# Attention in a decoder layer: values of four heads in one batch, scores behind the transposes

**Profiler page.** The page is one execution under the profiler, slowest core; times in us unless marked ns, Lnnn a source line. Parts: engine busy times, 40 slices in busy tenths (PEclk is TensorE's granted clock), DMA queues, the critical chain, the costliest instruction groups (busy, mean ns, idle before and its releaser), DMA issues.

```text
span 946.1 us, 22082 instructions
## 1 busy us (share of the span) xinstructions
PE 777.6 (82%) x8502; PEld 547.9 (58%) x8502; DVE 576.2 (61%) x1556; ACT 476.5 (50%) x1296; POOL 137.2 (15%) x239
## 2 busy tenths in 40 slices
PE   4577176898989999789999989999668999999464
PEld 2354043565666666456676666677455777777343
DVE  4334014867858777466767758885385677777222
ACT  2143032766757677456767667774015655655000
POOL 2104000011110112021011110100060012212233
PEclk9889579999999999799999999999799999999687
DMA  9837948047465776897567564521638001000232
GB/s 298 302 134 133 182 145 272 22 117 218 134 200 160 209 218 183 155 200 228 171 205 212 160 195 143 168 59 36 238 89 312 12 36 44 27 31 23 98 97 69
DMA packets 108774, 140.29 MB, mean 148 GB/s; under 512 B 8332, under 2 KB 98093, under 8 KB 107776
## 3 DMA queue, kind: packets, MB, share of 16 engines
q1 hardware_dynamic: 100224, 115.13, 39.0%
q0 software_dynamic: 8448, 23.76, 11.3%
HBM read 81.68 MB, written 59.66 MB: 149 GB/s over the span
## 4 chain that ended last, share of the span: by engine, by line
PE 59%; DVE 9%; issue 5%; DMA 5%; ACT 2%; POOL 1%; POOLq 0%; SPq 0%; DVEq 0%; ACTq 0%
PE ps L1406 11%; PE ps L1448 9%; PE ps L1598 7%; PE ps L1426 7%; PE ps L1564 7%; PE ps L1395 7%; PE ps L1298 3%; DVE far L987 3%; DMA bias<-rel 2%; PE ps L1580 2%; DMA xin<-slots 2%; DVE pT L1004 2%; PE ps L1466 1%; PE ps L1676 1%; ACT rel_out L734 1%
## 5 line engine op out<-in xcount | busy, mean ns | idle before, releaser
L784 ACT ACTIVATE prob<-ps,low 128x384 f32<-128x384 f32 (+7 forms) x256 | 190.9, 751 | 45.9 <-DVE low L991 44.5
L1406 PE MATMUL ps<-idf,prob 128*128 128x128 f32 x1152 | 172.8, 278 | 14.5 <-DVE pT L1004 12.2
L1406 PEld LDWEIGHTS ps<-idf,prob 128*128 128x128 f32 x1152 | 134.0, 143 | 54.3 <-issue 42.7
L797 ACT COPY bandT<-ps 128x384 f32<-128x384 f32 (+2 forms) x192 | 87.3, 455 | 70.9 <-PE ps L1406 68.8
L586 POOL DMA_DIRECT2D q<-qparts x96 | 53.5, 565 | 459.0 <-PE ps L1395 430.0
L987 DVE TENSOR_REDUCE far<-ps 128x1 f32<-128x640 f32 (+4 forms) x160 | 88.9, 556 | 48.6 <-PE ps L1395 32.6
L1395 PE MATMUL ps<-k,q 96*128 96x512 bf16 (+3 forms) x384 | 106.8, 337 | 7.4 <-ACT prob L784 5.9
L991 DVE CUSTOM_DVE_ANT_0 ps<-ps,bias,far 128x384 f32<-128x384 f32 x160 | 100.1, 626 | 5.7
L1448 PE MATMUL ps<-bandT,pvt 128*64 128x64 f32 x2688 | 93.9, 226 | 9.1 <-issue 6.0
L1448 PEld LDWEIGHTS ps<-bandT,pvt 128*64 128x64 f32 x2688 | 85.6, 140 | 20.1 <-issue 19.5
L848 ACT ACTIVATE xp<-ps,xlow 128x77 f32<-128x77 f32 x256 | 78.8, 361 | 31.6 <-DVE xlow L1113 31.6
(11 more groups left out here) (161 smaller groups left out, 1035.4 us busy)
## 6 DMA issues: line engine op xcount, KB each, us to landing
bias<-rel SPq DMA_DIRECT2D x48, 768.0 KB, 6.6
rel<-rel_out SPq DMA_DIRECT2D x56, 512.0 KB, 3.8
q<-qparts POOLq DMA_DIRECT2D x96, 64.0 KB, 4.1
slots<-blank SPq DMA_DIRECT2D x1, 4112.0 KB, 14.4
xin<-slots SPq DMA_DIRECT2D x8, 514.0 KB, 3.5
rel<-border POOLq DMA_DIRECT2D x1, 4096.0 KB, 21.0
bias<-rel SPq DMA_DIRECT2D x8, 512.0 KB, 5.2
pvt<-pvrows POOLq DMA_DIRECT2D x3, 1024.0 KB, 7.4
```

The costliest lines, as they stand in the source:

```text
L784: nc.scalar.activation(probs_of(n, 0, (i + 1) * P), score(n), ACT.Exp, bias=low[:, h % 4:h % 4 + 1], scale=-1.0).then_inc(s_exp, 1)
L797: ins = nc.scalar.copy(to, ps[:, T_BANK + 1, (a - k0) * P:(z - k0) * P].rearrange("p (k n) -> p k n", n=P))
L1406: mm = pe.transpose(ps[:, T_BANK + bank, (kb - k0) * P:(kb - k0 + 1) * P], probs_of(n, kb * P, (kb + 1) * P), idf[:, :])
```

**Timings so far.**

| what | value |
| --- | --- |
| median of 3 executions | 955.88 us (954.8 to 959.63) |
| profiled execution | 948.1 us, span 946.1 us |
| PE (TensorE matmul) busy | 777.6 us, 82% |
| PEld (TensorE weight load) busy | 547.9 us, 58% |
| DVE (VectorE) busy | 576.2 us, 61% |
| ACT (ScalarE) busy | 476.5 us, 50% |
| transposes, L1406 | 172.8 us busy, 14.5 us idle before them |
| value matmuls, L1426 | 7% of the chain that ended last |
| granted TensorE clock | 0.933 of full speed |

**Reference program.**

```python
Q, K, V = (proj(Wq), proj(Wk), proj(Wv))            # 16 heads of 16
scores = jnp.einsum('bhqd,bhkd->bhqk', Q, K) / SCALE
scores = scores + jnp.einsum('bhqd,qkd->bhqk', Q, pek[idx]) / SCALE
scores = jnp.where(causal[None, None], scores, -jnp.inf)
attn = jax.nn.softmax(scores, axis=-1)
out = jnp.einsum('bhqk,bhkd->bhqd', attn, V)
out = out + jnp.einsum('bhqk,qkd->bhqd', attn, pev[idx])
out = out.transpose(0, 2, 1, 3).reshape(b, s, D) @ Wo.T
```

**Patch.** Three things are done. The value matmuls of a quad are issued as one batch behind the transposes of the next quad's first head. The scores that stood just before a head's transposes are issued just behind the transposes of the head before it. Of the copies out of the transposes, those of bank 0 go to ScalarE for every fourth head where i is 5 or more; the waits for free places in SBUF are made once for each quad and engine. The relative scores, the relative values, their places and all arithmetic are the same.

```diff
--- before.py
+++ after.py
@@ -298,6 +298,16 @@
                     before = uses[bank_][-1] if uses[bank_] else GROUPS
                     uses[bank_].append(before + (bank_ in [bank for bank, _, _ in banks_of(i_, h_)]))
 
+        def turned_by_act(st, h, bank):
+
+            return bank == 1 or (STEPS[st][1] >= 5 and h % 4 == 3)
+
+        def first_of_quad(st, h, by_act):
+
+            mine = [h_ for h_ in range(h - h % 4, h + 1)
+                    if any(turned_by_act(st, h_, bank) == by_act for bank, _, _ in banks_of(STEPS[st][1], h_))]
+            return mine[0] == h
+
         def transposed(st, h, k0, k1):
 
             i = STEPS[st][1]
@@ -786,17 +796,18 @@
 
             def copy_t(st, h):
 
+                waited = False
                 for bank, k0, k1 in banks_of(STEPS[st][1], h):
-                    if bank == 1:
-                        act.wait_ge(s_t[1], uses[1][st * HEADS + h])
-
-                        act.wait_ge(s_av, st * QUADS + h // 4 + 1)
-
-                        act.wait_ge(s_rv, 4 * st + 4)
+                    if turned_by_act(st, h, bank):
+                        if not waited and first_of_quad(st, h, True):
+                            act.wait_ge(s_av, st * QUADS + h // 4 + 1)
+                            act.wait_ge(s_rv, 4 * st + 4)
+                            waited = True
+                        act.wait_ge(s_t[bank], uses[bank][st * HEADS + h])
                         for to, a, z in transposed(st, h, k0, k1):
-                            ins = nc.scalar.copy(to, ps[:, T_BANK + 1, (a - k0) * P:(z - k0) * P].rearrange(
+                            ins = nc.scalar.copy(to, ps[:, T_BANK + bank, (a - k0) * P:(z - k0) * P].rearrange(
                                 "p (k n) -> p k n", n=P))
-                        ins.then_inc(s_tc[1], 1)
+                        ins.then_inc(s_tc[bank], 1)
 
             def copy_out(st):
 
@@ -994,12 +1005,11 @@
             def copy_t(st, h):
 
                 for bank, k0, k1 in banks_of(STEPS[st][1], h):
-                    if bank == 0:
+                    if not turned_by_act(st, h, bank):
+                        if first_of_quad(st, h, False):
+                            dve.wait_ge(s_av, st * QUADS + h // 4 + 1)
+                            dve.wait_ge(s_rv, 4 * st + 4)
                         dve.wait_ge(s_t[0], uses[0][st * HEADS + h])
-
-                        dve.wait_ge(s_av, st * QUADS + h // 4 + 1)
-
-                        dve.wait_ge(s_rv, 4 * st + 4)
                         for to, a, z in transposed(st, h, k0, k1):
                             ins = nc.vector.tensor_copy(to, ps[:, T_BANK, (a - k0) * P:(z - k0) * P].rearrange(
                                 "p (k n) -> p k n", n=P))
@@ -1412,21 +1422,18 @@
                 pe.wait_ge(s_oc, st + 1)
                 pe.matmul(ps[:, O_BANK, :], zb[:, 0:P], zb[:, :], start=True, stop=False, skip_group_check=True)
 
-            def values(st, c, k0, k1):
-
-                if k0 == k1:
-                    return
+            def values(st, c):
+
                 b, i = STEPS[st]
                 for bank in range(2):
                     pe.wait_ge(s_tc[bank], uses[bank][st * HEADS + 4 * c + 3])
-                for kb in range(k0, k1):
+                for kb in range(i + 1):
                     for k in range(4):
                         h = 4 * c + k
                         probs = pT[:, c % 2, k, kb, :] if kb < i - 2 else bandT[:, st % 2, kb + 2 - i, h, :]
                         mm = pe.matmul(ps[32 * k:32 * k + VW, O_BANK, c * P:(c + 1) * P],
                                        values_of(b, kb, h), probs, start=False, stop=False, skip_group_check=True)
-                if k1 == i + 1:
-                    mm.then_inc(s_av, 1)
+                mm.then_inc(s_av, 1)
 
             def rel_values(st, g):
 
@@ -1475,14 +1482,13 @@
                 mm.then_inc(s_of, 1)
 
             pe.wait_ge(s_z, 1)
-            for n in issued_at(-1):
+            for n in issued_at(-1) + issued_at(0):
                 scores(n)
             for st in range(LAST + 1):
-                blocks = STEPS[st][1] + 1
                 for h in range(HEADS):
-                    for n in issued_at(st * HEADS + h):
+                    transposes(st, h)
+                    for n in issued_at(st * HEADS + h + 1):
                         scores(n)
-                    transposes(st, h)
                     if h in PAIR_AT and st < LAST:
                         rel_scores(st + 1, PAIR_AT.index(h))
                     if h in QUARTER_AT and st > 0:
@@ -1491,18 +1497,14 @@
                         fold_values(st - 2)
                     if h == 1 and st > 1:
                         turn_back(st - 2)
-                    c, k = h // 4, h % 4
-                    if h in (0, 1) and st > 0:
-                        last = STEPS[st - 1][1] + 1
-
-                        values(st - 1, QUADS - 1, last * h // 2, last * (h + 1) // 2)
-                    if c > 0:
+                    if h == 0 and st > 0:
+                        values(st - 1, QUADS - 1)
+                    if h % 4 == 0 and h > 0:
                         if h == 4:
                             zero_out(st)
-
-                        values(st, c - 1, blocks * k // 4, blocks * (k + 1) // 4)
+                        values(st, h // 4 - 1)
             fold_values(LAST - 1)
-            values(LAST, QUADS - 1, 0, STEPS[LAST][1] + 1)
+            values(LAST, QUADS - 1)
             turn_back(LAST - 1)
             for g in range(4):
                 rel_values(LAST, g)

```

**After the run.** The kernel now needs 3.6% more time.

The kernel with the change takes 990.93 us (median of 4 runs, 988.93 to 994.82); the kernel before took 956.97 us beside it. The ratio is 1.0359, with a 95% interval of 1.0315 to 1.0402: 34 us slower, where 947 us was forecast.

What follows compares the result with a forecast made beforehand. The prediction took TensorE to bound the wide query steps, where most attention time lies. From 955.9 us it took 16 us for fewer value groups and added 7 us for longer waits: 947 us, range 935 to 959.

Steps and rivals of the forecast that it cites:

- The saving of 16 us by fewer groups: Value matmuls in attention: batches save 122 groups at 0.13 us each, 16 us off the kernel.
- TensorE sets the end there, so this lies on the path.: Wide query steps: TensorE, busy 29.07 and 28.55 of 30 us, bounds them, so the 16 us shortens the kernel.
- Scores issued early were to feed VectorE through the batch.: Scores behind the transposes reach VectorE before relative values and batch, so VectorE and ScalarE work through a batch; no size given.
- The growth of the waits, put at 7 us: TensorE's waits for the exponential and VectorE's copies, 17.6 us in all, grow by an estimated 7 us.
- The way to the slower side that the prediction named: Wide steps, i of 5 to 7: 72 heads without values lose 0.3 us more each, 22 us, giving 962 us; slower: 0.16.
- nothing but scores: In three of four heads, only scores stand between one head's transposes and the next, so TensorE's waits should grow; no separate size.

**Why the prediction was wrong.**

The change costs 34 us, and two causes that add up were found. The batch of values alone made the kernel 2.1% slower (977.97 us), the scores behind the transposes alone 1.7% (971.07 us), the copies given to ScalarE nothing (954.20 us).

**The saving of 16 us by fewer groups was real and bought nothing.** The prediction counted 122 groups of value matmuls less at 0.13 us each. With the batch alone, the busy time of the value matmuls fell from 103.5 to 85.1 us, 0.15 us a group. But TensorE's idle time within attention rose from 41.5 to 86.9 us, as this line for the batch alone shows (length of the window, then PE busy):

```profile
164.90:693.00 528.10, 441.19 (x7088) 338.49 (x7104) 360.73 (x990) 327.10 (x632) 53.28 (x96) 0.97 0.53 153
```

**The step that failed: "TensorE sets the end there, so this lies on the path."** It was read from busy shares of 95% and more over windows of 30 us. Such a share does not say that the other engines have room. In a round with i = 5 (from one head's transposes to the next head's) VectorE's two minima and copy take 1.68 us from the first start to the last end. TensorE had transposes, scores and, in most heads, relative scores and a quarter of the values: both were through at about the same time. That VectorE was on the path too is shown by the kernel before with nothing changed but a shorter far minimum on VectorE (the minimum over the keys ahead of the last three blocks, cut to 4 columns of 128 to 640): 932.81 us, ratio 0.9741. TensorE was the busiest engine there, yet 23 us went with work taken from VectorE.

**The main cause of the batch's part: a quarter of the values between two heads had been free in many rounds, and the batch is paid in full.** With i = 5 the round from head 7 to head 8 takes 2.03 us with 16 value matmuls in it (the kernel before) and 2.03 us without them (the batch alone). There TensorE has 1.37 us of work and then stands idle for 0.67 us, until VectorE has copied the last transposes out. The path that fills the round leads from scores, issued 0.34 us ahead of the transposes, over VectorE's two minima to its copy, which stands behind them in the queue, and from there to the next transposes. It is longer than the work of either engine, because VectorE has run dry under the relative values or the batch before it and can start only with the scores. Where two rounds without filler follow each other (heads 10 and 11), the second takes 1.60 us, VectorE's own pace from one far minimum to the next. Over the steps with i of 4 to 7, the four rounds in sixteen that hold a batch grew by 29.5 us together, and the twelve others gave back 11.6. In all, TensorE's wait for VectorE's copies grew from 12.2 us in 23 pieces to 42.9 us in 72, which is two thirds of its 45 us of new idle time.

Two runs bear that out. Giving ScalarE 24 of VectorE's copies, one in four where i is 5 or more, cut this wait to 34.1 us. Cutting the far minimum cut it to 14.9 us, and the batch's cost in the steps with i of 4 to 7 from 17.9 to 7.4 us.

What stays open is the rest, and it is large. With the far minimum cut, the batch still cost 15.6 us in all, where an account by VectorE's pace alone had expected none; 6.9 us of it lie in steps with i under 4. And with the copy ahead of the later head's minimum (and the early scores) the rounds without values fell to 1.29 us where i is 5, TensorE's wait for the copies was 8.9 us, and still the batch cost 2% (1.0188 against 0.9983). So the path above is the cause in the wide steps of the queues as they were; another order of the queues moved the waits and did not end them, and what sets the cost then is not shown. The granted clock over attention was 0.97 with the change and 0.98 before; 1% of 450 us of TensorE work would be 4.5 us at most, an estimate, and it wasn't tried by itself.

**Scores issued early were to feed VectorE through the batch.** They did not. The order was changed on TensorE alone, and the queues of the others kept the old one. ScalarE took the copy of the relative scores before the exponential, and TensorE now issued those relative scores behind the scores, which wait for the exponential of the head before: a ring of 2.20 us for one head. VectorE took the pick of the relative values before the next minimum, so scores that were ready lay idle until TensorE had gone through the relative values: VectorE stood still for 87.2 us before picks, where the kernel before had 51.0 us. Putting the exponential ahead of the copy brought 971.07 to 964.78 us; putting the minimum ahead of the pick as well brought it to 952.63 us, no slower than the kernel before. So this part of the cost goes away when the three queues agree: it is their mismatch. One rival was not tried, that the new order of the two queues gains something by itself and so hides a cost of the early scores.

The Trainium skill, "PSUM — Partial Sum Buffer", section "Engine vs sequencer instructions", says that the queues of ScalarE and VectorE are strictly first in, first out. The traces agree: the minimum of finished scores waited 1.93 us behind a pick. The Trainium skill, "Perfetto Trace Analysis", section "Matmul Optimizations", advises matmuls back to back in batches, because the engine scales its power with its use. Here one such batch made the kernel 2.1% slower, and the granted clock over attention did not rise (0.98 before, 0.97 with the batch alone); the measurement decides.

**The growth of the waits, put at 7 us, was the mis-sized term.** It was bounded by half of the waits that the old trace showed, 17.6 us. Nothing ties new waits to old ones: the old ones were small because the rounds were balanced. With the change the waits of scores for the exponential and of transposes for VectorE's copy came to 31.9 and 19.7 us, 33.5 us more than before, and TensorE's whole idle time in attention grew by 51 us. The way to the slower side that the prediction named, heads without values at the pace of copies and exponentials, was the right mechanism and too small: 0.3 us for each of 72 heads of wide steps, 22 us, gave 962 us, where the batch alone added 45 us of idle time. It also had "nothing but scores" between the transposes of three heads in four; in nine of those twelve heads of a step relative scores or relative values stand there. And it left out that the early scores would cost something of their own.

**What to carry to other kernels.**

Where two engines work in lockstep with one or two places between them, compare them in each round of the loop, not by their busy shares over a stage. Filler can be free in a round that another engine holds open, and the same filler in one batch is paid in full while the rounds that it leaves get no shorter. Before moving work from between two rounds, follow the path across the engines from one round to the next, and see whether the round would end sooner without the filler. When one engine's issue order is changed, write down the order of every queue that answers it and move those too; if a wait is asked for earlier, look for the ring that leads through the in-order queues back to it.

**What the hardware showed that was not expected.**

Putting the values into one group lowered the busy time of TensorE's matmuls and raised that of its weight loads: with the batch alone the value matmuls were busy 18.4 us less (103.5 to 85.1 us) and all weight loads 17.8 us more (547.9 to 565.7 us), at the same number of weight loads. The scores issued behind the transposes raised the busy time of the transposes from 172.8 to 182.1 us with the early scores alone, at the same count; with both queues in the new order it was 182.4 us and the kernel no slower than before. And an engine busy for 28.55 of 30 us was not the only limit: 0.1 to 0.7 us less for each far minimum on another engine took 23 us from the kernel.
